# A fused attention and MoE kernel: second pass's G in the first two steps, first tiles normalised earlier, part of the lo split and the first bias moved on GpSimd

**Profiler page.** The page is one execution under the profiler, slowest core; times in us unless marked ns, Lnnn a source line. Parts: engine busy times, 40 slices in busy tenths (PEclk is TensorE's granted clock), DMA queues, the critical chain, the costliest instruction groups (busy, mean ns, idle before and its releaser), DMA issues.

```text
span 1075.9 us, 19076 instructions
## 1 busy us (share of the span) xinstructions
PE 988.8 (92%) x7012; PEld 885.1 (82%) x7012; DVE 687.1 (64%) x1506; ACT 484.8 (45%) x1041; POOL 524.1 (49%) x571
## 2 busy tenths in 40 slices
PE   8799999698999999999999799999999997639893
PEld 5699989587899989999998699999999996328773
DVE  3688878894767567676645677777777776441111
ACT  4566667443433334243323555656656553413330
POOL 1477858694110010011000467776676776446775
PEclk9999999999999999999999899999999999859997
DMA  9000002200221020201200000000000001926883
GB/s 308 2 2 2 2 2 79 80 1 1 79 80 52 29 79 0 78 16 64 86 2 1 1 2 1 2 2 1 1 2 2 1 1 54 344 81 159 217 196 45
DMA packets 49123, 57.88 MB, mean 54 GB/s; under 512 B 5000, under 2 KB 45328, under 8 KB 49040
## 3 DMA queue, kind: packets, MB, share of 16 engines
q1 hardware_dynamic: 42896, 48.38, 13.6%
q0 software_dynamic: 6144, 8.39, 4.3%
HBM read 44.18 MB, written 12.58 MB: 53 GB/s over the span
## 4 chain that ended last, share of the span: by engine, by line
PE 63%; POOL 7%; DMA 4%; DVE 3%; issue 2%; ACT 1%; DVEq 0%; SPq 0%; POOLq 0%
PE banks L1220 15%; PE banks L1203 15%; PE banks L714 10%; PE banks L692 10%; PE banks L704 3%; DMA out<-f1.yo,f1.rows 2%; PE banks L1628 2%; POOL f1.xg L1806 2%; PE banks L527 2%; POOL f0.acc L1452 1%; PE banks L535 1%; POOL f0.scaled L1449 1%; POOL out L1814 1%; DMA f1.xg<-xn_rows,f1.rows 1%; PE banks L702 1%
## 5 line engine op out<-in xcount | busy, mean ns | idle before, releaser
L1297 ACT ACTIVATE f0.hid<-banks,f0.b 128x512 f32<-128x512 f32 x128 | 87.9, 687 | 239.2 <-PE banks L1203 230.3
L1220 PE MATMUL banks<-f0.w_hi,f0.h_hi 128*128 128x256 f32 x512 | 146.4, 286 | 1.6 <-DVE f0.h_lo L1351 1.6
L1220 PE MATMUL banks<-f0.w_lo,f0.h_hi 128*128 128x256 f32 x512 | 143.4, 280 | 0.0
L1220 PE MATMUL banks<-f0.w_hi,f0.h_lo 128*128 128x256 f32 x512 | 143.4, 280 | 0.0
L1001 POOL TENSOR_TENSOR a1.pT_lo<-a1.pT,a1.pT_hi 128x640 fp32r<-128x640 f32 x64 | 100.5, 1570 | 69.1 <-ACT a1.pT L791 69.1
L1349 DVE CAST f0.h_hi<-f0.hid 128x512 fp32r<-128x512 f32 x128 | 57.6, 450 | 117.2 <-ACT f0.hid L1297 116.9
L137 POOL TENSOR_TENSOR wait_carry<-one 128x1 f32<-128x1 f32 x35 | 7.8, 224 | 246.1 <-DVE f0.xn L1332 132.9
L692 PE MATMUL banks<-g_hi,xT_hi 128*128 128x308 f32 x384 | 123.6, 322 | 1.3 <-DVE xT_lo L857 1.3
L692 PE MATMUL banks<-g_hi,xT_lo 128*128 128x308 f32 x384 | 118.3, 308 | 0.0
L692 PE MATMUL banks<-g_lo,xT_hi 128*128 128x308 f32 x384 | 118.1, 308 | 0.0
L1220 PEld LDWEIGHTS banks<-f0.w_hi,f0.h_hi 128*128 128x128 f32 x512 | 96.2, 188 | 7.1 <-DVE f0.h_lo L1351 2.1
(11 more groups left out here) (227 smaller groups left out, 2665.8 us busy)
## 6 DMA issues: line engine op xcount, KB each, us to landing
stage<-f_w SPq DMA_DIRECT2D x16, 1024.0 KB, 6.7
f1.w<-f_w SPq DMA_DIRECT2D x48, 256.0 KB, 4.1
x_res<-x_in SPq DMA_DIRECT2D x4, 1024.0 KB, 12.3
xn_rows<-f1.xn SPq DMA_DIRECT2D x4, 1024.0 KB, 6.6
out<-x_res SPq DMA_DIRECT2D x4, 1024.0 KB, 10.0
stage<-a_wqT SPq DMA_DIRECT2D x1, 1024.0 KB, 5.9
stage<-a_wo SPq DMA_DIRECT2D x1, 1024.0 KB, 8.3
w_next<-a_wk SPq DMA_DIRECT2D x1, 768.0 KB, 6.9
```

Source lines behind the costliest of these rows:

```text
L1220: mm = pe.matmul(y_of(i, t), ht[:, i % RING, bass.ts(t, P)], w2_of(wt, j, f), start=(f == 0 and n == 0 and t % 2 == 0), stop=(f == FT - 1 ...
L1297: act.activation(hid[:, i % 2, :], h_bank[i % 2][:], ACT.Gelu, bias=b1[:, j, f:f + 1]).then_inc(gelu_done, 1)
```

**Old kernel.**

| | before |
|---|---|
| time, median of 3 runs | 1078.6 us (1077.83 to 1078.7) |
| profiled execution, its own time | 1077.71 us |
| its span | 1075.9 us |
| TensorE matmul busy | 988.8 us (92%) |
| VectorE busy | 687.1 us (64%) |
| ScalarE busy | 484.8 us (45%) |
| GpSimd busy | 524.1 us (49%) |
| one step of the MoE phase on TensorE (from one L1220 group of the chain of waits to the next, 324.17 to 326.97) | 2.80 us |

**Computes.**

```python
x = x + xattn0(layernorm(x), ctx)   # 8 heads of 64, softmax over 77 keys
x = x + ffn0(layernorm(x))          # 8 experts 256 -> 1024 -> 256
x = x + xattn1(layernorm(x), ctx)   # 16 heads of 64
x = x + ffn1(layernorm(x))          # expert choice: 16 experts take 64 rows each

# ffn0, per batch:
logits = hidden.mean(axis=1) @ gate_w
top_w, top_i = top_k(softmax(logits), 2); top_w /= top_w.sum()
out = sum over the 2 chosen e of w_e * (gelu(hidden @ w1[e] + b1[e]) @ w2[e] + b2[e])
```

**Patch.** In the first pass of either attention phase the setup of the second pass is made in steps 0, 1, 4 and 6, its first two halves (G) in banks 4 and 5. In the second attention the first two tiles are normalised ahead of the first hi part. Of the first expert's eight lo pieces VectorE makes the first four, one step later than it began before, and GpSimd the last four, ahead of its sums. The remaining tiles 5 to 7 of the first batch are turned in steps 4 to 6 and not 1 to 3 of the MoE phase; combT moves from step 5 to 7, the routing of the other batches from steps 13 to 16, its combT from 21 to 22. GpSimd adds the bias to the first four tiles after 12 of its 24 tile sums.

```diff
--- before.py
+++ after.py
@@ -475,6 +475,8 @@
         MISC = (6, 7)
         SETUP_STEPS = (0, 2, 4, 6)
 
+        FIRST_STEPS, FIRST_G = (0, 1, 4, 6), (4, 5)
+
 
 
 
@@ -501,9 +503,10 @@
             now = {}
             if prep_due(s + AHEAD):
                 now["prep"] = numbered(("prep", s + AHEAD), MISC[1:])
-            if s % NT in SETUP_STEPS and s // NT + 1 < PASSES:
-                j = SETUP_STEPS.index(s % NT)
-                now["setup"] = numbered(("setup", s // NT + 1, j), MISC if j < SETUP - 1 else MISC[:1])
+            steps = SETUP_STEPS if s >= NT else FIRST_STEPS
+            if s % NT in steps and s // NT + 1 < PASSES:
+                j = steps.index(s % NT)
+                now["setup"] = numbered(("setup", s // NT + 1, j), FIRST_G if s < KD else MISC if j < SETUP - 1 else MISC[:1])
             uses.append((now, at))
 
         def used_before(s):
@@ -801,7 +804,7 @@
             for use in FIRST_USES:
                 for m in next_of_first(use[0]):
                     project_copy(1, m)
-                if use[1] == ("setup", 0, SETUP - 1):
+                if use[0] == (SETUP - 1 if load else 0):
                     for u in range(AHEAD):
                         normalise(act, u)
                 misc(*use)
@@ -968,9 +971,9 @@
                     front.route_dve(dve, 0, 0, 0, 1)
                 if front and s == UNITS:
                     front.route_dve(dve, 0, 1, 0, 1)
-                if front and UNITS <= s < UNITS + PIECES0 // 2:
+                if front and UNITS < s <= UNITS + PIECES0 // 4:
                     for piece in (0, 1):
-                        split_lo(2 * (s - UNITS) + piece)
+                        split_lo(2 * (s - UNITS - 1) + piece)
                 for b in range(LATE, B):
                     t = s - STATS_FROM * (b - LATE)
                     if 0 <= t < NT:
@@ -1030,6 +1033,11 @@
                     normalise_probs(s - 1)
                 if LAG_T <= s < UNITS + LAG_T:
                     probT_lo(s - LAG_T)
+                if front and s == UNITS + LAG_T:
+                    pool.wait_ge(front.raw_free, PIECES0 // 2)
+                    for piece in range(PIECES0 // 2, PIECES0):
+                        pool.wait_ge(front.raw_hi, piece + 1)
+                        front.split_lo(pool, 0, piece)
                 if s + AHEAD < UNITS and prep_due(s + AHEAD):
                     add_bo(s + AHEAD)
                 for b in range(LATE, B):
@@ -1109,7 +1117,10 @@
         t_bank = [pr.bank[6], pr.bank[7]]
 
         PARTS = [(0, 1), (1, B)]
-        COMBT_AT, ROUTE_AT, COMBT2_AT = TPC + 1, TPC + 9, TPC + 17
+        FIRST_PREP_AT = TPC
+        COMBT_AT, ROUTE_AT, COMBT2_AT = FIRST_PREP_AT + NT - TURNED0, 16, 22
+
+        SUMS_AHEAD = 12
 
         def place(b):
 
@@ -1144,8 +1155,10 @@
 
         def preps_of_step(i, first, last):
 
+            if first and FIRST_PREP_AT <= i < COMBT_AT:
+                return [TURNED0 + i - FIRST_PREP_AT]
             if i < TPC:
-                return [] if first and TPC + i < TURNED0 else [TPC + i]
+                return [] if first else [TPC + i]
             if i >= NEXT_LN and i < NEXT_LN + TPC and not last:
                 return [NT + i - NEXT_LN]
             return []
@@ -1392,7 +1405,7 @@
                     if i < HT:
                         split_hidden(b, i)
                         if first:
-                            if i == 0:
+                            if i == FIRST_PREP_AT - 1:
                                 normalise(0, TURNED0)
                             if i == LAG:
                                 dve.wait_ge(att["rstd_done"], B)
@@ -1451,9 +1464,10 @@
                     pool.wait_ge(pool_acc_done, n - 1)
                     ins = pool.tensor_tensor(to, to, scaled[:, t % 2, :], ALU.add)
                 ins.then_inc(pool_acc_done, 1)
-            pool.wait_ge(bias_copied, 1)
-            for t in range(TPC):
-                add_bias(0, t)
+                if n + 1 == SUMS_AHEAD:
+                    pool.wait_ge(bias_copied, 1)
+                    for tile in range(TPC):
+                        add_bias(0, tile)
 
             def body(b, first, last):
                 for t in range(TPC, NT):
```

**Effect.** Change in run time: +0.79%.

| | before | changed |
|---|---|---|
| time, median | 1078.7 us (5 runs) | 1087.7 us (5 runs, 1085.03 to 1089.29) |
| profiled execution, its own time | 1077.71 us | 1089.29 us |
| its span | 1075.9 us | 1087.5 us |

Ratio 1.0079, 95% interval 1.0061 to 1.0098: 0.8% slower. The forecast was 4.3 us faster.

A forecast was written before the change was run, and what follows sets the result against it. TensorE, 92% busy, was taken to bound nearly all of the kernel, so only its gaps could pay: 3.7 + 4.4 - 3.8 = 4.3 us faster, 1074.3 us, 8 in 10 between 1069.5 and 1078.5.

The forecast's parts named there:

- The stall in step 19: First MoE batch: ScalarE sits on the next weights' load, holding the next GELU; TensorE, with 6.3 us of work, stalls 3.8 us.
- The first batch up to the routing: MoE start: lo pieces on GpSimd and later turned tiles let TensorE reach the routing sooner; 4.4 us gained after waiting for GpSimd.
- the 5 us forecast: First MoE batch: with four pieces on GpSimd and turned tiles four steps later, output 0 starts about 5 us earlier.
- 3.7 us together: Starts of both attention phases: 1.3 us off each from the new setup, about 1.1 us more off the second.
- The two xn calls: Start of the second attention: normalising ahead of the hi parts takes about 1.1 us more off that phase.
- The forecast of the other side: First MoE batch: GpSimd's sums 4 us later, step 19's stall 6 us with lower clock; attention gain partly lost, about 1079 us.

**Why the prediction was wrong.**

It forecast 1074.3 us, 4.3 us faster; the kernel took 1087.7 us, 9.0 slower. Of its three terms two failed, by about the same amount. The stall in step 19 was put at 3.8 us and cost 10.6. The first batch up to the routing was to gain 4.4 us and lost 1.5.

**The main cause.** The routing of the other batches moved three steps, and what uses it did not move along. ScalarE splits the next batch's weights from step 19 on, and since the change the load of these weights is issued in that very step. Between the routing and the bias product the kernel lost 10.6 us. With the eight splits moved three steps as well, that stretch lost 4.1 us and the kernel took 1079.2 us in place of 1087.7. With the routing moved alone on the kernel before, the stretch lost 10.0 us, the kernel took 1096.0 us in place of 1078.3, and it showed the same two stalls. Putting the routing back and keeping the rest gave 1084.9 us, because TensorE then waited 9.3 us for GpSimd's sums: the move was needed for the longer chain on GpSimd, and what was wrong was to leave the splits behind.

**The step that failed: "TensorE, which has 6.3 us of work, stalls about 3.8 us".** This is the stall on the late load. Its mechanism was named, and its first gap was 4.3 us: the split started 4.9 us after the load was issued, and GELU 20 ended 10.5 us after GELU 19. The price was short by two terms. The routing's softmax and comb (the gate weights spread over the experts) stand on VectorE in steps 20 and 21, behind the hidden parts of the late GELU, and TensorE asks for comb in step 22, where before it had asked in step 21 for what was made in step 18: 3.1 us more. This second wait is the move's own: with the splits moved out of the load's way it was still 2.4 us, and with the transposes that read comb put behind an output product 1.0 us. And behind the gaps the granted clock was 0.66 to 0.76 for 12 us, part of it at 1.2 GHz, which cost 3.2 us. The term was 10.6 and not 3.8.

After the exponential ScalarE loads its GELU table again: 1.28 us, and the GELU starts 0.01 us behind it. The Trainium skill, "ScalarE: Activation LUTs", section "What ACT_TABLE_LOAD costs", has 1283 ns for the load, which this trace shows, and about 1380 ns of drain with it, which this trace does not show.

**The other step that failed: "4.4 us remain" in the first batch up to the routing.** The idea was that TensorE's 4.4 us gap at 209.8 us came from VectorE's lo parts and xn, so that four pieces on GpSimd would let TensorE reach the moved routing at 249.6 us, with only GpSimd's sums (end near 253) to wait for. This was read wrongly from the old trace, and it did not come: TensorE was ready at 253.75 us, 0.8 us earlier than before at equal work, and it had a head start of 1.5 us at the first hidden product. So on TensorE itself nothing of the gain was left. Three things took it:

- In the old kernel the lo pieces took only 1.3 us of VectorE's time between the first hidden product and xn, and these were not saved. While GpSimd made its four pieces, two small instructions on VectorE took 1.01 and 0.93 us where before they took 0.17 and 0.16 us. This is so in all five kernels that have pieces on GpSimd and in none of the three that have not; no run moves the pieces alone. VectorE's first hidden hi part came 6.4 us behind the first hidden product, before 5.8 us.
- Output product 0 came 4.3 us earlier, near the 5 us forecast, but 1.5 us of it were that head start, about 0.6 us were transposes put off to later steps, and 1.0 us was a faster clock in one hidden product. TensorE's gaps between the first hidden product and output product 0 fell only from 4.4 to 3.2 us (0.7 and 2.5).
- The low clock then stood behind the new 2.5 us gap, for 1.6 us in output product 0 and hidden product 3, and the turned tiles, now in steps 4 to 6 (three steps later, where the prediction says four), and combT had gaps of 0.6, 0.3 and 0.8 us ahead of them, where before one of 0.7 stood.

GpSimd added 2.1 us to that. Because combT had moved from step 5 to 7, the bias of the first four tiles was copied at 231.6 us, not 226.9, and GpSimd, with 12 sums done at 227.0, waited 4.7 us for it in the middle of its chain. The sums ended at 255.7 us; I had counted 253. With the biases after 16 sums that wait was gone and the time 1085.3 us, likely 2.4 us better (the intervals overlap). Level with the old kernel at equal work at the routing's second product (264.45 us against 256.02 + 8.4), the changed kernel had lost its head start of 1.5 us there; with the splits three steps later, where the 2.5 us gap had no low clock behind it, it lost 0.1 us. The routing's first part, narrow products, ran at a granted clock of 0.66 and took 5.7 us, where before it ran at 1.00 and took 4.0; before, a 1.6 us gap stood behind it, so this cost nothing at the next product.

**"3.7 us together" in the attention phases.** This term, 1.3 us off each phase and 1.1 us more off the second by two xn calls made earlier, came out near in size and wrong in its parts. In the traces the first phase was 2.1 us shorter and the second 1.0 us with these parts alone (3.0 and 0.9 in the whole change), so that the sum came near is in part luck. The two xn calls (the normalised tiles) were to take 1.1 us off by standing ahead of the hi parts, and the first scores came 0.5 us later. They read shift, and VectorE writes shift only behind four residual adds and a memset. ScalarE before (hi part of G, shift by VectorE, xn):

```profile
587.29 0.69 ACT L549 ACTIVATE g_hi<-banks 128x616 fp32r<-128x616 f32 x1 [4.20 <-PE banks L527]
...
589.15 0.12 DVE L924 SCALAR_TENSOR_TENSOR shift<-mean,rstd 128x24 f32<-128x24 f32 x1
...
591.11 1.09 ACT L611 ACTIVATE a1.xn<-x_res,shift,rstd 128x256 f32<-128x256 f32 x2
```

and in the changed kernel:

```profile
597.85 1.66 DVE L1379 SCALAR_TENSOR_TENSOR x_res<-banks,route_w,x_res 128x256 f32<-128x256 f32 x4 [2.37 <-PE banks L1233]
...
599.72 1.12 DVE L917 MEMSET a1.en<- 128x1280 f32 x1 [0.22 <-issue]
...
600.76 0.12 DVE L927 SCALAR_TENSOR_TENSOR shift<-mean,rstd 128x24 f32<-128x24 f32 x1
...
600.92 1.09 ACT L614 ACTIVATE a1.xn<-x_res,shift,rstd 128x256 f32<-128x256 f32 x2 [6.21 <-DVE shift L927]
...
601.91 1.23 ACT L552 ACTIVATE g_hi<-banks 128x616 fp32r<-128x616 f32 x2
```

The in-order ScalarE now waits 6.2 us for shift with the hi parts of G behind it, 3 us later than they could be, and the first scores come 9.1 us after the phase's first product, not 8.6. The xn calls were not run apart from the new setup steps; the order in the rows is what shows this. In the time nothing of the attention gain is shown: these parts alone took 1078.1 us against 1078.3, ratio 0.9998 (0.9983 to 1.0013).

**The forecast of the other side** (sums 4 us later, a stall of 6 us with the low clock behind it) had the right places and too small a size: 1079 us, where 1087.7 came.

**What to carry to other kernels.**

When a producer moves by some steps, list every user of it and its distance in steps before and after. Here a load issued in the step in which an in-order engine first waits for it made TensorE wait 4.3 us, and a further user one step behind its producer waited 3.1 us again. When work goes to an idle engine, look at the instructions of the other engines beside it: here two of VectorE's took 1.6 us longer together, where 1.3 us of work had been taken off it. When work is moved ahead on an in-order engine, look at when its operands are written, not at when its engine is idle: a wait moves ahead with it. A gap on TensorE may have a low clock behind it (here 3.2 us behind gaps of 4.3 and 3.1 us), so give it a price with and without.

**What the runs showed of the hardware.**

The granted clock fell after some gaps and not after others. After the 4.3 us gap the matmuls of 512 columns of hidden product 22 started 0.43 us apart in place of 0.23, about half the rate, and after the 3.1 us gap that followed it the rate stayed low until 294.4 us, 4 us more. The same 2.5 us gap ahead of output product 0 had a clock of 0.69 to 0.74 behind it from 208 to 214 us in the changed kernel and of 1.00 in the one with the splits later; that is 1.6 us of difference between two executions of the same instructions. The 1.2 and 1.6 us gaps of the kernel before at 247 and 253 us brought no fall (1.00 there), while the 2.1 us gap of the changed kernel was followed by 0.66 for 5 us, in which only the narrow products ran (one output row each). GpSimd takes four lo pieces of 128x512 in 5.04 us, 1.26 us each, with VectorE at work beside it, where VectorE took 0.68 us for one at its shortest; h_lo on VectorE took 0.69 us while GpSimd stood still, up to 1.11 us beside GpSimd's sums and 1.25 us beside a bias add. A conversion of 128x8 numbers on VectorE took 0.17 us with GpSimd idle and 1.01 us beside GpSimd's lo pieces.
